# Attention projections split into three parts of the tokens, a new token order, and another order of the last attention steps

## What was changed

The tokens of a tile are now in the order frame, clip: the clips are loaded in another order, and column `k*8 + a` of the token rows belongs to tile `a`, so the columns of one tile lie 8 apart. Of q and k, three parts of 128 columns for each half of the tokens are multiplied instead of two of 192: EARLY (frames 0 to 3, tiles 0 to 3), the part with `t == 1` (frames 0 to 3, tiles 4 to 7) and LATE (frames 4 and 5, all tiles). Frames are counted here within a half clip, so that 0 to 3 are the first batch. The EARLY groups start when the first batch is copied; three of them stand ahead of the turning of the last batch, and the dummy matmuls there are gone. k is stored by tiles, and q and the token rows are read by tile with a stride. The turned probabilities and the values use contiguous columns, and ScalarE puts the values into token order with four copies in place of two. ScalarE takes the copies of projection groups ahead of the exponential in the first four steps, and the values ahead of the exponential in the others. The first half of the second normalisation, its turning and its copies stand one step earlier, and the rest is cut in two pieces. Tables of ScalarE are loaded at other places.

```diff
@@ -101,10 +101,14 @@
 GROW = SECTIONS * TAPS0
 ATT_LOADS = 12
-QKV_FIRST = 6
-QKV_REST = (3, 3, 2, 2)
-REST = [("q", 0, 1, 4), ("q", 1, 1, 5), ("q", 2, 1, 6), ("v", 0, 0, 7), ("v", 1, 0, 4), ("k", 0, 1, 5),
-        ("k", 1, 1, 7), ("k", 2, 1, 6), ("v", 0, 1, 7), ("v", 1, 1, 4)]
+EARLY, LATE = 0, 2
+QKV = ([("qk"[k // 3], k % 3, EARLY, (4, 7)[k % 2]) for k in range(6)]
+       + [("qk"[k // 3], k % 3, LATE, (5, 6, 4, 7, 5, 6)[k]) for k in range(6)])
+QKV_EARLY, QKV_FIRST = 6, 12
+QKV_REST = (2, 3, 3, 2)
+QKV += [("v", 0, 0, 7), ("v", 1, 0, 4), ("v", 0, 1, 5), ("v", 1, 1, 6), ("q", 0, 1, 7),
+        ("q", 1, 1, 6), ("q", 2, 1, 7), ("k", 0, 1, 6), ("k", 1, 1, 6), ("k", 2, 1, 7)]
...
 BATCHES = ((0, 4), (4, 5), (5, 6))
 PROJ_RSTD, LN1_RSTD = (1, 2, 5), (3, 4, 6)
-LN2_RSTD = 6
+LN2_RSTD, LN2_TILES = 6, ((0, 3), (3, 5), (5, 6))
...
@@ -504,29 +508,40 @@
             if not isinstance(value, int) or value > 0:
                 eng.wait_ge(s, value)
-        def qkv_group(g):
-            if g < QKV_FIRST:
-                return "qk"[g // 3], g % 3, 0, (4, 5, 6, 7, 0, 2)[g]
-            return REST[g - QKV_FIRST]
+        def of_part(cols, t):
+            if t == LATE:
+                return cols.rearrange("p (g k) -> p g k", k=HALF)[:, :, HALF - P:]
+            v = cols.rearrange("p (g k a) -> p g k a", k=KT, a=NT)
+            return v[:, :, 0:P // PAIRS_T, NT // 2 * t:NT // 2 * (t + 1)]
+        def as_part(cols, t):
+            if t == LATE:
+                return cols.rearrange("p (g k) -> p g k", k=P)
+            return cols.rearrange("p (g k a) -> p g k a", k=P // PAIRS_T, a=NT // 2)
+        def of_tile(cols, a):
+            return cols.rearrange("p (k a) -> p k a", a=NT)[:, :, a]
         def qkv_copy(g, copy):
-            what, c, t, b = qkv_group(g)
+            what, c, t, b = QKV[g]
             if what == "q":
-                return copy(qT[:, c, HALF * t:HALF * t + HALF], ps[:, b, 0:HALF])
+                return copy(of_part(qT[:, c, :], t), as_part(ps[:, b, 0:2 * P], t))
             if what == "k":
-                return copy(kT[:, c, HALF // 2 * t:HALF // 2 * (t + 1)], ps[:, b, 0:HALF // 2])
+                keys = kT[:, c, :].rearrange("p (a k) -> p k a", k=KT)
+                if t == LATE:
+                    return copy(keys[:, P // PAIRS_T:, :], ps[:, b, 0:P].rearrange("p (k a) -> p k a", a=NT))
+                return copy(keys[:, 0:P // PAIRS_T, NT // 2 * t:NT // 2 * (t + 1)],
+                            ps[:, b, 0:P].rearrange("p (k a) -> p k a", a=NT // 2))
             for odd in range(2):
                 rows = slice(WIDE * odd, WIDE * odd + KT)
                 last = copy(v_pairs[rows, c, NT // 2 * t:NT // 2 * (t + 1), :, HD * odd:HD * odd + HD],
                             ps[rows, b, 0:2 * E].rearrange("p (a i d) -> p a i d", i=HALF_HEADS, d=HD))
             return last
...
-        def by_clip(k, copy, buf, turned):
-            for h in (0, 1) if k == 0 else (slice(0, 2),):
-                last = copy(buf.rearrange("p (par q h j) -> p j h q par", par=2, h=2, j=NF)[:, BATCHES[k][0]:BATCHES[k][1], h],
-                            turned.rearrange("p (j h q par) -> p j h q par", h=2, par=2, q=CLIPS // 2)[:, :, h])
+        def by_pair(k, copy, buf, turned):
+            out = buf.rearrange("p (par f k a) -> p par f k a", par=2, f=NF, a=NT)[:, :, BATCHES[k][0]:BATCHES[k][1]]
+            turned = turned.rearrange("p (f k par a) -> p par f k a", k=2 * PAIRS_T, par=2, a=NT)
+            for par in (0, 1) if k == 0 else (slice(0, 2),):
+                last = copy(out[:, par], turned[:, par])
             return last
...
@@ -869,44 +886,57 @@
             def qkv(g):
-                what, c, t, b = qkv_group(g)
+                what, c, t, b = QKV[g]
                 o = ps[:, b, :]
                 if what == "v":
                     for a in range(NT // 2):
-                        tok = slice(HALF * c + KT * (NT // 2 * t + a), HALF * c + KT * (NT // 2 * t + a + 1))
                         for k, y_rows in enumerate((yT_a, yT_b)):
+                            keys = of_tile(y_rows[:, HALF * c:HALF * (c + 1)], NT // 2 * t + a)
                             for odd in range(2):
-                                last = nc.tensor.matmul(o[WIDE * odd:WIDE * odd + KT, E // 2 * a:E // 2 * (a + 1)], y_rows[:, tok],
+                                last = nc.tensor.matmul(o[WIDE * odd:WIDE * odd + KT, E // 2 * a:E // 2 * (a + 1)], keys,
                                                         wv_sb[k][:, E // 2 * odd:E // 2 * (odd + 1)], start=(k == 0), stop=(k == 1))
                 else:
                     w = wq_sb if what == "q" else wk_sb
                     for par in range(2):
-                        tok = slice(HALF * par + HALF // 2 * t, HALF * par + HALF // 2 * (t + 1))
                         cols = slice(P * c + HD * (1 - par), P * c + HD * (1 - par) + P)
+                        at = P * par if what == "q" else 0
                         for k, y_rows in enumerate((yT_a, yT_m)):
-                            if what == "q":
-                                last = nc.tensor.matmul(own_cols(o[:, 0:HALF], par), w[k][:, cols], y_rows[:, tok].rearrange("p (q t) -> p q t", t=FRAMES),
-                                                        start=(k == 0), stop=(k == 1))
-                            else:
-                                last = nc.tensor.matmul(o[:, 0:HALF // 2], w[k][:, cols], y_rows[:, tok],
-                                                        start=(par == 0 and k == 0), stop=(par == 1 and k == 1))
+                            last = nc.tensor.matmul(as_part(o[:, at:at + P], t), w[k][:, cols],
+                                                    of_part(y_rows[:, HALF * par:HALF * (par + 1)], t),
+                                                    start=(k == 0 and (par == 0 or what == "q")),
+                                                    stop=(k == 1 and (par == 1 or what == "q")))
                 last.then_inc(qkv_done, 1)
             pe.wait_ge(att_in, ATT_LOADS * 16)
+            pe.wait_ge(yTa_ready, 1)
+            pe.wait_ge(yTb_ready, 1)
+            for g in range(3):
+                wait(pe, early_copied, g - 1)
+                qkv(g)
+            turn_tokens1(2)
+            for g in range(3, QKV_EARLY):
+                pe.wait_ge(early_copied, g - 1)
+                qkv(g)
             pe.wait_ge(yTa_ready, len(BATCHES))
             pe.wait_ge(yTb_ready, len(BATCHES))
-            for g in range(QKV_FIRST):
+            for g in range(QKV_EARLY, QKV_FIRST):
+                if g in (8, 9):
+                    pe.wait_ge(early_copied, g - 3)
+                elif g == 10:
+                    pe.wait_ge(qk_by_act, 1)
+                elif g == 11:
+                    pe.wait_ge(qk_by_dve, 1)
                 qkv(g)
-            pe.wait_ge(qk_by_act, QKV_FIRST // 2)
-            pe.wait_ge(qk_by_dve, QKV_FIRST // 2)
+            pe.wait_ge(qk_by_act, 3)
...
@@ -914,7 +944,7 @@
             def scores(a):
                 if a == NT // 2:
-                    pe.wait_ge(rest_copied, 8)
+                    pe.wait_ge(rest_copied, 10)
                 wait(pe, shifted, a)
                 for r in range(4):
                     rows = slice(32 * r, 32 * r + 32)
@@ -923,7 +953,7 @@
                 for c in range(3):
                     for r in range(4):
                         rows = slice(32 * r, 32 * r + 32)
-                        last = nc.tensor.matmul(ps[0:TT, r, KT * c:KT * c + KT], qT[rows, c, TT * a:TT * a + TT],
+                        last = nc.tensor.matmul(ps[0:TT, r, KT * c:KT * c + KT], of_tile(qT[rows, c, :], a),
                                                 kT[rows, c, KT * a:KT * a + KT], start=False, stop=True, skip_group_check=True)
                 last.then_inc(scores_done, 1)
...
                 wait(pe, att_copied, a)
                 for i in range(HALF_HEADS):
                     last = nc.tensor.transpose(ps[:, 4 + i // 3, TT * (i % 3):TT * (i % 3) + TT],
@@ -948,37 +976,34 @@
                 if a == 0:
                     pe.wait_ge(rest_copied, 7)
                 if a == 1:
-                    pe.wait_ge(rest_copied, 9)
+                    pe.wait_ge(rest_copied, 10)
                 for par, i in VALUES:
-                    at = TT * (i // 4)
-                    last = nc.tensor.matmul(own_cols(ps[32 * (i % 4):32 * (i % 4) + 32, 7, at:at + TT], par), v_pairs[:, par, a, i, :],
-                                            own_cols(attT[a % 2][:, i, :], par), start=True, stop=True)
+                    at = TT * (i // 4) + KT * par
...
+                                            attT[a % 2][:, i, KT * par:KT * par + KT], start=True, stop=True)
                 last.then_inc(values_done, 1)
             pe.wait_ge(pairs_ready, 1)
             for step_a in range(NT + 2):
                 if step_a < NT:
                     scores(step_a)
-                if step_a == NT + 1:
```

(172 more changed lines are left out.)

7 lines of the change are left out of this document (2 added, 5 removed).

## The program it belongs to

```python
h = x[:, None, :]                                 # x: (64 clips, 4000 samples)
for w, g, b, s in zip(conv_ws, ln_gs, ln_bs, strides):   # seven convolutions, 128 channels
    h = gelu(layernorm(conv1d(h, w, s), g, b))
h = layernorm(h, fln_g, fln_b) @ proj_w + proj_b  # (64 clips, 12 frames, 192)

n = layernorm(h)                                  # attention, 12 heads of 16, within one clip
q, k, v = (n @ W.T + b for W, b in ((Wq, bq), (Wk, bk), (Wv, bv)))
h = h + softmax(q @ k.T / 4) @ v @ Wo.T + bo      # a clip's 12 tokens see only each other

n = layernorm(h)                                  # 8 experts, the best 2 used, and a shared one
gates = top2(softmax(n @ router_w))
routed = sum(gates[e] * ((silu(n @ w_gate[e]) * (n @ w_up[e])) @ w_down[e]) for e in range(8))
shared = (silu(n @ ws_gate) * (n @ ws_up)) @ ws_down
alpha = sigmoid(n @ sg_w + sg_b)
out = h + alpha * shared + (1 - alpha) * routed
```

## Baseline

| What | Value |
|---|---|
| Time, median of 3 runs | 533.76 us (530.83 to 534.77) |
| Profiled execution, its own time | 530.81 us |
| Its span | 529.0 us |
| PE (TensorE matmul) busy | 508.7 us, 96% |
| DVE (VectorE) busy | 316.2 us, 60% |
| POOL (GpSimd) busy | 276.8 us, 52% |
| ACT (ScalarE) busy | 273.2 us, 52% |
| Chain that ended last, by engine | PE 81%, ACT 6%, DVE 5%, issue 5%, POOL 2% |

### Profiler output for the unedited kernel

One profiled execution on the slowest core, in us unless ns is written; L12 is line 12 of the kernel. 1 busy time (PEld: TensorE's weight loads), 2 busy tenths in 40 slices (PEclk: granted clock), 3 DMA queues, 4 the chain that ended last, 5 costly groups with the idle time before them and its releaser, 6 DMA issues.

```text
span 529.0 us, 11904 instructions
## 1 busy us (share of the span) xinstructions
PE 508.7 (96%) x4217; PEld 490.0 (93%) x4217; DVE 316.2 (60%) x725; ACT 273.2 (52%) x439; POOL 276.8 (52%) x350
## 2 busy tenths in 40 slices
PE   9889999999999999999999999889999799999997
PEld 7789999999999999999999999779898699999996
DVE  3667777777777777777784455856257655222222
ACT  1466767676767676767674457553155452012111
POOL 2565858585858585858533379755313200145434
PEclk9999999999999999999999999999999799999999
DMA  6300000000000000000007100001500000500001
GB/s 172 102 1 1 2 2 0 0 0 0 0 0 0 0 0 0 0 0 0 0 1 303 56 2 2 0 2 38 186 2 2 2 1 4 239 0 1 0 1 45
DMA packets 6495, 15.45 MB, mean 29 GB/s; under 512 B 1424, under 2 KB 5311, under 8 KB 5696
## 3 DMA queue, kind: packets, MB, share of 16 engines
q1 hardware_dynamic: 6464, 15.03, 8.3%
HBM read 13.82 MB, written 1.20 MB: 28 GB/s over the span
## 4 chain that ended last, share of the span: by engine, by line
PE 81%; ACT 6%; DVE 5%; issue 5%; POOL 2%; POOLq 0%; ACTq 0%; DVEq 0%
PE ps L676 26%; PE ps L1011 6%; PE ps L727 6%; PE ps L684 4%; PE ps L686 4%; PE ps L685 4%; PE ps L658 4%; ACT early L1075 3%; PE ps L990 2%; PE ps L991 2%; PE ps L994 2%; PE ps L992 2%; PE ps L993 2%; PE ps L620 2%; PE ps L650 2%
## 5 line engine op out<-in xcount | busy, mean ns | idle before, releaser
L1059 ACT ACTIVATE sq<-ps 128x512 f32<-128x512 f32 (+3 forms) x107 | 60.1, 562 | 114.8 <-PE ps L686 81.5
L1236 POOL TENSOR_TENSOR rstd<-vare,neg_half 128x4 f32<-128x4 f32 (+3 forms) x107 | 104.2, 974 | 9.7 <-POOL vare L1233 2.6
L676 PE MATMUL ps<-shared,x 128*128 128x128 f32 (+1 forms) x696 | 104.5, 298 | 0.4 <-ACT x L1066 0.4
L676 PEld LDWEIGHTS ps<-shared,x 128*128 128x128 f32 x696 | 93.6, 191 | 4.0 <-ACT x L1066 0.6
L676 PE MATMUL ps<-shared,early 128*128 128x128 f32 x672 | 89.5, 275 | 1.5 <-ACT early L1075 0.8
L1233 POOL TENSOR_TENSOR vare<-var,eps 128x4 f32<-128x4 f32 (+3 forms) x107 | 27.4, 257 | 116.6 <-DVE var L1381 116.6
L1381 DVE TENSOR_REDUCE var<-sq 128x4 f32<-128x512 f32 (+3 forms) x107 | 67.7, 632 | 34.3 <-ACT sq L1059 34.1
L676 PEld LDWEIGHTS ps<-shared,early 128*128 128x128 f32 x672 | 82.9, 192 | 2.2 <-ACT early L1066 0.9
L1228 POOL TENSOR_TENSOR rstd<-vare,neg_half 128x10 f32<-128x10 f32 x40 | 78.1, 1954 | 7.7 <-DVE vare L1354 6.6
L1388 DVE TENSOR_TENSOR yn<-ps,rstd 128x512 f32<-128x512 f32 (+3 forms) x107 | 68.2, 638 | 9.3 <-POOL rstd L1236 8.9
L1066 ACT ACTIVATE x<-ps,col 128x512 f32<-128x512 f32 (+3 forms) x96 | 71.3, 743 | 4.1 <-PE ps L727 4.1
(11 more groups left out here) (215 smaller groups left out, 956.8 us busy)
## 6 DMA issues: line engine op xcount, KB each, us to landing
x<-gate_table SPq DMA_DIRECT2D x1, 3072.0 KB, 9.4
shared<-in_down SPq DMA_DIRECT2D x1, 1728.0 KB, 7.9
wg_a<-in_gate SPq DMA_DIRECT2D x1, 1152.0 KB, 5.5
wg_b<-in_gate SPq DMA_DIRECT2D x1, 1152.0 KB, 7.9
wu_a<-in_up SPq DMA_DIRECT2D x1, 1152.0 KB, 10.0
wu_b<-in_up SPq DMA_DIRECT2D x1, 1152.0 KB, 12.3
shared<-in_x SPq DMA_DIRECT2D x2, 450.0 KB, 6.0
shared<-in_conv_w SPq DMA_DIRECT2D x1, 640.0 KB, 7.6
```

The lines of the kernel that those rows point to most:

```text
L676: return nc.tensor.matmul(prod[g.bank][:, P * t:P * (t + wide)], src[:, P * frame:P * frame + P], cw[:, base + block:base + block + wide, ...
L1236: pool.tensor_tensor(rstd[:, g.par, 0:t], vare[:, g.par, 0:t], neg_half[:, 0:t], ALU.pow).then_inc(rstd_done, 1)
```

## Forecast, written ahead of the run

It took TensorE, never resting from about 374 to 402 us, as the bound, then the tile-to-tile chain through VectorE. Gains of 3 - 1 + 1.5 = 3.5 us gave 530.2 us, range 526.5 to 534.

## Measured

Run time went up by 1.6%.

| What | Before | After |
|---|---|---|
| Time, median | 533.89 us (530.83 to 534.77, 4 runs) | 540.69 us (539.88 to 541.99, 4 runs) |
| Ratio after / before | | 1.0156 (95% interval 1.0118 to 1.0193) |
| Profiled execution, its own time | 530.81 us | 540.36 us |
| Its span | 529.0 us | 538.6 us |
| First product of the hidden units | 422.05 us | 431.61 us |

The change made the kernel slower, outside the forecast range of 526.5 to 534 us. The last two rows of the table say where the time went: the first hidden unit starts 9.56 us later, and what follows is as long as before. The convolutions are out of it too, since the turning of the first batch of tokens starts at 367.58 us before and at 367.52 us after.

The account below looks back on a forecast made before the run.

Parts of the forecast that it names:

- I give 1 us of it back: Attention loop, steps 2 and 3: TensorE waits before the values because ScalarE copies groups first; 1 us off the 3 us.
- the strongest way to a slower time: Stride-8 token reads make half the q and k instructions take twice as long: about 8 us more, kernel about 538 us.
- The front, 3 us: EARLY q and k groups replace dummy instructions from 370.3 to 373.7 us, moving 3 us out of TensorE's busy stretch.
- The end, 1.5 us: End of attention: first tokens normalised and turned a step (3.3 us) earlier, partly taken back by four copies and norm; 1.5 us gained.

## Looking back

### Why the prediction was wrong

**Main cause.** TensorE's clock fell from 2.4 to 1.2 GHz in the middle of the attention loop and stayed there for 27 us (granted clock 0.50 from 401 to 428 us), so that a step of the loop took 4.66 us where it took about 3.3 us before (and 3.2 to 3.9 us in the changed kernel with two waits filled, as long as the clock was up). Filling two waits of TensorE with 8 dummy matmuls in all, and nothing else, took the changed kernel from a ratio of 1.0156 to 1.0044 (by medians from 1.0127 to 1.0063). So half of the loss or more, and about 70% by the ratios, is the clock. Three executions of the filled kernel without any lowered clock took 531.82 to 532.73 us, with the kernel before at 531.09 us on that chip; they suggest that nearly all of it is, but they are three of ten. In the profiled run the clock falls after two things in a row: a wait of TensorE (0.99 us idle before the values of the first tile), which comes from the new order of the loop, and scores that read q as weights with a stride of 8 columns (1.04 us in place of 0.49 us for 24 instructions). With q stored by tiles alone the kernel took 531.07 us, and with the order of the loop as before alone 531.55 us, against 530.91 us before. By these medians it took both to lose. It is not a strict rule: with the old order and strided scores one execution of ten still took 538.03 us at a mean clock of 0.977.

**The step that failed: "I give 1 us of it back".** The prediction saw that ScalarE would now copy groups ahead of the exponential and the turned scores, and that TensorE would wait before the values of the first two tiles. It priced this at 1 us in all, as idle time. The places were right. The idle time was 0.99 us ahead of the first tile's values and 0.74 us ahead of the second's, and with q contiguous and the clock up it was 0.99 us each, so somewhat more than the term; there these waits and the rest of the new order cost 0.9985 - 0.996 = 0.25%, or 1.3 us. The reason was only in part right: of the first 0.99 us, 0.30 us is ScalarE's other work ahead of the copy, while 0.63 us is the copy itself, which TensorE no longer covers because its projection groups now stand ahead of the turning. What made the forecast fail is that the term had no price for the clock. In the kernel before the window from 410 to 420 us had a granted clock of 0.73, with TensorE busy for 7.14 of 10 us, so the clock could be seen to fall in this loop.

**A term that was missing: q as weights.** The prediction named the stride as the strongest way to a slower time, about 538 us, but at the wrong place. It doubted the q and k products that stream the token rows; these took 0.114 us per 128 columns, as planned. What got slow is the scores, where q itself is the stationary operand with a stride of 8. The sum had nothing for that. Put alone into the kernel before, it cost 3.2 us (ratio 1.0061), of which 1.1 us showed in the profiled execution at full clock. That 538 us lies near the 540.69 us measured is a coincidence, as the time was lost in another way.

**The front, 3 us: moved as forecast, but worth less.** q and k start 3.69 us earlier (370.05 against 373.74 us). When the scores start, at 381.73 against 382.32 us, twelve groups of 10.96 us are done, where before it were six of 8.08 us (4.16 + 3.92). That is 2.9 us of products moved out of the loop, and 0.6 us besides. The prediction took 3 us of it as time won, since TensorE never rested there. In the kernel with q stored by tiles and the old order, VectorE's maximum for the last tile starts 43.18 us after the turning of the first batch, against 44.29 us before: 1.1 us were won by then. Its chain that ended last runs through VectorE and ScalarE from 393.6 to 396.4 and from 398.8 to 401.8 us, so TensorE no longer sets the pace alone once work is taken from it.

**The end, 1.5 us: 1.1 us.** From the maximum of the last tile to the first hidden unit that kernel takes 9.08 us, before 10.18 us. No run took the new end alone, so this is read from two traces and not shown by an experiment, and what took the rest is open. For the same kernel the forecast would be 3 + 1.5 = 4.5 us, as the 1 us given back belongs to the order that it does not have. It measured 2.2 us in the profiled runs, where the stretch from the turning of the first batch to the first hidden unit went from 54.47 to 52.26 us. In time it took 529.75 us, 2.1 us less than before by its ratio (0.996, interval 0.9934 to 0.9986). What follows the first hidden unit shifted rigidly, as forecast.

**What stays open.** Why the long fall of the clock needs both ingredients. With q contiguous there was more idle time (busy 8.01 of 10 us between 390 and 400 us) and no fall before about 414 us. With the old order the strided scores were followed only by a short dip at 384 to 388 us, which the changed kernel has too, in the profiled run. "TensorE: Matmul & The Clock Gate" of the Trainium skill (section "What's actually happening") says that the lower level is the default and that activity releases it. The runs agree in this much, that dummy matmuls in the waits held the upper level, and that the kernel fell out of it after 0.99 us of idleness and 1.04 us of slow scores. Whether slow loading of weights bears on the clock was not measured by itself, nor was TensorE's new order apart from ScalarE's.

### What to carry to other kernels

Price a new wait of TensorE by what the clock does after it, not by its idle time alone: in this loop of narrow products, a wait of 1 us and slow scores were followed by 27 us at half clock, and eight dummy matmuls in two such waits took most of the loss back by the ratios. Look for the wait in TensorE's own order too: where it turns a tile, another engine copies the result and TensorE then uses it, independent products belong in between. When data are reordered, ask of each product which operand now has a stride. Streamed in runs of four float32 columns it was free. As weights, one column in eight, it doubled the time of the scores (96 columns of weights, 48 streamed) and added 12% to the v products (48 columns of weights, 96 streamed). Test two suspects one at a time and together, since either edit alone would have passed as the whole cause.

### What the runs showed of the hardware that was not expected

- Weight loads of 96 columns, float32, 32 rows, with a stride of 8 columns: 24 score instructions in 1.04 us against 0.49 us with neighbouring columns. At the lower clock they took 1.02 us, so the clock does not set their time.
- The clock stayed at 1.2 GHz while TensorE was busy for 10.00 of 10 us, between 410 and 420 us, with scores, turnings, values and output products. It rose near 428.3 us, in the first of six products that turn 128 x 128 tokens (0.41 us, the next ones 0.11 us each).
- In the profiled runs with no wait, one wait and two waits filled, TensorE spent 30.8, 20.5 and 10.2 us at the lower level, and they took 540.36, 537.45 and 535.86 us. This is one execution of each, and the first is from an earlier set. Between executions the relation is loose: the kernel before took 529.75 to 534.99 us at one and the same mean clock of 0.987.
